# Transposes of q, k and the probabilities by 32x32 turns on VectorE and a DRAM round trip, in place of TensorE

**Trace summary.** The page is one execution under the profiler, slowest core; times in us unless marked ns, Lnnn a source line. Parts: engine busy times, 40 slices in busy tenths (PEclk is TensorE's granted clock), DMA queues, the critical chain, the costliest instruction groups (busy, mean ns, idle before and its releaser), DMA issues.

```text
span 1768.1 us, 30942 instructions
## 1 busy us (share of the span) xinstructions
PE 1732.8 (98%) x10690; PEld 1545.3 (87%) x10690; DVE 1144.4 (65%) x2460; ACT 889.0 (50%) x2667; POOL 657.1 (37%) x621
## 2 busy tenths in 40 slices
PE   6999999999999999999999999999999997999998
PEld 5999999999999999899999999999999995888886
DVE  6666666666666666666666666666656568787786
ACT  5555555555555555555555555555555554222231
POOL 6444444444444444444444444444444442000000
PEclk9999999999999999999999999999999998999999
DMA  5222222222132222121322222222121222011000
GB/s 178 82 56 71 59 71 59 71 60 72 60 119 59 71 59 72 46 71 57 119 60 71 59 71 59 72 60 71 60 71 59 71 66 84 1 48 34 14 24 24
DMA packets 88569, 114.61 MB, mean 65 GB/s; under 512 B 8528, under 2 KB 41808, under 8 KB 88528
## 3 DMA queue, kind: packets, MB, share of 16 engines
q1 hardware_dynamic: 88528, 114.07, 21.2%
HBM read 107.75 MB, written 6.29 MB: 65 GB/s over the span
## 4 chain that ended last, share of the span: by engine, by line
PE 96%; DVE 3%; DMA 1%; issue 0%; ACT 0%; POOL 0%; DVEq 0%; SPq 0%; ACTq 0%; POOLq 0%
PE bank L846 27%; PE bank L844 27%; PE bank L845 27%; PE bank L900 6%; PE bank L877 3%; PE bank L890 3%; PE bank L892 2%; PE bank L851 1%; DVE work L684 1%; PE bank L975 0%; DMA y<-in_x 0%; DVE rows L629 0%; DMA raw<-in_L_ffn_w 0%; DVE kvt_lo L691 0%; DVE kvt_lo L543 0%
## 5 line engine op out<-in xcount | busy, mean ns | idle before, releaser
L844 PE MATMUL bank<-w_hi,kvt_hi 128*128 128x256 f32 (+1 forms) x1536 | 510.4, 332 | 3.6 <-DVE kvt_lo L543 1.9
L846 PE MATMUL bank<-w_hi,kvt_lo 128*128 128x256 f32 (+1 forms) x1536 | 491.0, 320 | 0.0
L845 PE MATMUL bank<-w_lo,kvt_hi 128*128 128x256 f32 (+1 forms) x1536 | 489.4, 319 | 0.0
L344 POOL TENSOR_TENSOR w_lo<-raw,w_hi 128x512 fp32r<-128x512 f32 x330 | 416.9, 1291 | 5.3 <-ACT w_hi L388 5.3
L339 POOL TENSOR_TENSOR ssq<-ssq,half 128x4 f32<-128x4 f32 x128 | 129.3, 1010 | 715.9 <-DVE ssq L564 715.8
L844 PEld LDWEIGHTS bank<-w_hi,kvt_hi 128*128 128x128 f32 x1536 | 291.4, 190 | 25.3 <-issue 4.3
L845 PEld LDWEIGHTS bank<-w_lo,kvt_hi 128*128 128x128 f32 x1536 | 291.4, 190 | 21.0
L846 PEld LDWEIGHTS bank<-w_hi,kvt_lo 128*128 128x128 f32 x1536 | 290.6, 189 | 20.4
L419 ACT ACTIVATE work<-bank,nmax 128x128 f32<-128x128 f32 x516 | 183.2, 366 | 147.4 <-DVE nmax L590 147.4
L396 ACT ACTIVATE parts<-bank 128x512 fp32r<-128x512 f32 x130 | 78.0, 600 | 333.7 <-PE bank L877 333.7
L844 PE MATMUL bank<-w_hi,parts 128*128 128x512 f32 x520 | 217.5, 418 | 5.7 <-DVE parts L573 5.7
(11 more groups left out here) (145 smaller groups left out, 3285.7 us busy)
## 6 DMA issues: line engine op xcount, KB each, us to landing
raw<-in_L_xattn_Wq SPq DMA_DIRECT2D x128, 256.0 KB, 2.9
raw<-in_L_xattn_Wo SPq DMA_DIRECT2D x128, 256.0 KB, 2.7
raw<-in_L_xattn_Wk SPq DMA_DIRECT2D x64, 128.0 KB, 2.3
raw<-in_L_xattn_Wv SPq DMA_DIRECT2D x64, 128.0 KB, 2.4
raw<-in_L_ffn_w SPq DMA_DIRECT2D x22, 256.0 KB, 2.8
y<-in_x SPq DMA_DIRECT2D x4, 1024.0 KB, 5.1
rows<-in_x SPq DMA_DIRECT2D x16, 256.0 KB, 3.1
rows<-in_ctx SPq DMA_DIRECT2D x16, 256.0 KB, 3.5
```

Of the source, the lines that this page charges most:

```text
L344: nc.gpsimd.tensor_tensor(w_piece(w_lo, par, j), raw[:, j % RING, :], as_fp32(w_piece(w_hi, par, j)), ALU.subtract).then_inc(w_lo_set, 1)
L844: mm(out, a_hi_, b_hi_, start=k == 0, stop=False)
L845: mm(out, a_hi_, b_lo_, start=False, stop=False)
L846: last = mm(out, a_lo_, b_hi_, start=False, stop=k == n - 1)
```

**Timings so far.**

| what | value |
|---|---|
| time, median of 3 runs (lowest to highest) | 1770.2 us (1769.37 to 1770.54) |
| span of the profiled execution | 1768.1 us |
| busy, share of the span: PE, PEld, DVE, ACT, POOL | 98%, 87%, 65%, 50%, 37% |
| chain that ended last, share by engine | PE 96%, DVE 3%, DMA 1% |
| bytes moved by DMA, mean rate, share of 16 engines' time | 114.61 MB, 65 GB/s, 21.2% |
| DVE L568 low part of the turned probabilities, 128x512 | 692 ns, x130 |
| DVE L578 turned k scaled into SBUF, 128x256 | 484 ns, x129 |
| ACT L396 high part of the turned probabilities, 128x512 | 600 ns, x130 |
| ACT L405 turned q copied into SBUF, 128x512 (100 us of steady steps) | 600 ns, x9 |
| ACT L419 exponentials, 128x128, four per step | 366 ns each, and 203 ns for reading each row sum |
| DVE L537 scale and shift SBUF to SBUF, 128x512 | 539 ns |
| POOL L344 low part of a piece of weights, 128x512 | 1291 ns, x330 |

**Reference program.**

```python
# x, ctx: (32, 64, 512) f32; 32 heads, 8 kv heads, head size 128
def _L0_xattn_ref(latents, context, Wq, Wk, Wv, Wo, q_norm_w, k_norm_w):
    kv = concatenate([context, latents], axis=1)                   # 128 keys per batch element
    q = (latents @ Wq).reshape(bsz, q_len, 32, 128).transpose(0, 2, 1, 3)
    k = (kv @ Wk).reshape(bsz, kv_len, 8, 128).transpose(0, 2, 1, 3)
    v = (kv @ Wv).reshape(bsz, kv_len, 8, 128).transpose(0, 2, 1, 3)
    q, k = rms_norm(q, q_norm_w), rms_norm(k, k_norm_w)
    qg = q.reshape(bsz, 8, 4, q_len, 128)
    scores = einsum('bhgqd,bhkd->bhgqk', qg, k) / sqrt(128)
    probs = softmax(scores)
    out = einsum('bhgqk,bhkd->bhgqd', probs, v)                    # back to (bsz, q_len, 4096)
    return out @ Wo

x = x + tanh(g_xattn[0]) * _L0_xattn_ref(layernorm(x), ctx, Wq, Wk, Wv, Wo, q_norm_w, k_norm_w)
x = x + tanh(g_ffn[0]) * _L0_ffn_ref(layernorm(x), ...)            # 3 experts, top 2; not touched by the change
```

**Change tried.** The ten transposes per step leave TensorE. VectorE turns the four 32x32 blocks in each row of blocks (`V.transpose`) of q, k and the probabilities, SyncE stores the result to a scratch tensor in DRAM by one transfer, and four transfers (one for each 32 partitions) gather the blocks back to where a 128x128 transpose has them. The weight of k's norm is multiplied in before the turn, by two instructions in place of one. The high part of the turned probabilities moves from ScalarE to VectorE and the low part from VectorE to GpSimd; ScalarE no longer copies the turned q, nor VectorE the turned k. The scores of a step are computed two steps after its projections (one before), and its output three (two before). v has four buffers (two before). `project_o` does its high products ahead of waiting for the low part. SyncE's list of issues is rewritten step by step, so that the round trips lie between the loads of the weights.

```diff
-SPLITS = [(0, 1, 2), (3, 4, 5), (6, 7), (8, 9)]
+SPLITS = [((0, 8), (0, 9), (1, 0)), ((1, 1), (1, 2), (1, 3)), ((1, 4), (1, 5)), ((1, 6), (1, 7))]
+LAG = 3
+QW = GRP * 32
+BW = QW + NB * 32
...
 # SyncE
+            def qk_blocks_out(i):
+                sp.wait_ge(qk_blocked, i * 64 + 128)
+                sp.wait_ge(qk_in, i * 64 + 128)
+                sp.dma_start(qk_dram.rearrange("i h j n -> (i h) j n"), qk_blk[:, :, :]).then_inc(qk_out, 16)
+            def qk_turned_in(m):
+                sp.wait_ge(s_done, m + 2)
+                sp.wait_ge(qk_out, m * 16 + 32)
+                for k in range(4):
+                    sp.dma_start(qk_T[k * 32:(k + 1) * 32, :, :], qk_dram[:, :, k, :].rearrange("i h n -> h i n")).then_inc(qk_in, 16)
+            def p_blocks_out(m):
+                sp.wait_ge(p_blocked, m * 64 + 192)
+                sp.wait_ge(p_in, m * 64 + 192)
+                sp.dma_start(p_dram.rearrange("g h j n -> (g h) j n"), p_blk[:, :, :]).then_inc(p_out, 16)
+            def p_turned_in(m):
+                sp.wait_ge(p_out, m * 16 + 64)
+                sp.wait_ge(pTlo_set, m + 3)
+                for k in range(4):
+                    sp.dma_start(p_T[k * 32:(k + 1) * 32, :, :], p_dram[:, :, k, :].rearrange("g h n -> h g n")).then_inc(p_in, 16)
+            def iteration(it, first=False, last=False, done_of=None):
+                for s in range(STEPS):
+                    i = it * STEPS + s
+                    if not (first and s == 0):
+                        qk_turned_in(i - 1)
+                    p_blocks_out(i - 2)
+                    ... # the step's two to three pieces of weights, rows of x and ctx
+                    p_turned_in(i - 2)
+                    qk_blocks_out(i)
...
 # GpSimd
+            def p_low(m):
+                pool.wait_ge(pThi_set, m + 4)
+                nc.gpsimd.tensor_tensor(pT_lo[:, :, :].rearrange("p b (g s) -> p b g s", g=GRP), turned_p,
+                                        as_fp32(pT_hi[:, :, :]).rearrange("p b (g s) -> p b g s", g=GRP), ALU.subtract).then_inc(pTlo_set, 1)
...
 # ScalarE, one step
-                    p_high(i - 2)
+                    softmax(i - 2)
                     q_part(i)
-                    for j in SPLITS[s % CELLS]:
-                        high_piece(it * 2 + s // CELLS + 1, j, 1 - s // CELLS)
-                    o_high(i - 2)
-                    q_turned(i - 1)
+                    for ahead, j in SPLITS[s % CELLS][:2]:
+                        high_piece(it * 2 + s // CELLS + ahead, j, (s // CELLS + ahead) % 2)
+                    o_high(i - LAG)
                     kv_part(i, s)
-                    softmax(i - 1)
+                    for ahead, j in SPLITS[s % CELLS][2:]:
+                        high_piece(it * 2 + s // CELLS + ahead, j, (s // CELLS + ahead) % 2)
...
 # VectorE
+            def block_q(i):
+                dve.wait_ge(qk_out, i * 16 + 16)
+                dve.wait_ge(q_set, i + 2)
+                V.transpose(qk_blk[:, :, 0:QW].rearrange("p j (g t) -> p j g t", g=GRP),
+                            qhat[:, :, :].rearrange("p g (j h) -> p j g h", j=4)).then_inc(qk_blocked, 32)
-            def p_low(m):
-                dve.wait_ge(pThi_set, m + 3)
-                V.tensor_tensor(pT_lo[:, :, :].rearrange("p b r -> p (b r)"), ps_tp[:, :],
-                                as_fp32(pT_hi[:, :, :]).rearrange("p b r -> p (b r)"), ALU.subtract).then_inc(pTlo_set, 1)
+            def p_high(m):
+                dve.wait_ge(p_in, m * 64 + 256)
+                V.tensor_copy(pT_hi[:, :, :].rearrange("p b (g s) -> p b g s", g=GRP), turned_p).then_inc(pThi_set, 1)
-            def k_turned(m):
-                dve.wait_ge(tqk_done, m + 2)
-                V.tensor_scalar(kT[:, :, :].rearrange("p b k -> p (b k)"), ps_tk[:, 0:NB * HD], kw, None, ALU.mult).then_inc(kT_set, 1)
             def scale_k(i):
-                V.tensor_tensor(khat[:, :, :], kv[:, :, 0, :], ssk[:, 2, :].unsqueeze(2).to_broadcast([P, NB, HD]),
-                                ALU.mult).then_inc(k_set, 1)
+                for b in range(NB):
+                    last = V.scalar_tensor_tensor(khat[:, b, :], kv[:, b, 0, :], ssk[:, 2, b:b + 1], kw[:, :], ALU.mult, ALU.mult)
+                last.then_inc(k_set, 1)
+            def block_k(i):
+                dve.wait_ge(k_set, i + 2)
+                V.transpose(qk_blk[:, :, QW:BW].rearrange("p j (b t) -> p j b t", b=NB),
+                            khat[:, :, :].rearrange("p b (j h) -> p j b h", j=4)).then_inc(qk_blocked, 32)
+            def block_p(m):
+                dve.wait_ge(p_out, m * 16 + 48)
+                dve.wait_ge(p_set, m + 3)
+                V.transpose(p_blk[:, :, :].rearrange("p j (r t) -> p j r t", r=GRP),
+                            prob[:, :, :].rearrange("p r (j k) -> p j r k", j=4)).then_inc(p_blocked, 64)
...
 # VectorE, one step
-                    p_low(i - 2)
-                    sum_q(i)
-                    k_turned(i - 1)
-                    scale_q(i, s)
-                    o_low(i - 2)
-                    k_sum_v_low(i, s)
-                    row_max(i - 1)
-                    scale_k(i)
-                    normalise(i - 1)
-                    add_y(i - 2, (s - 2) % CELLS)
+                    row_max(i - 2)
+                    p_high(i - LAG)
+                    normalise(i - 2)
+                    block_p(i - 2)
+                    sum_q(i)
+                    o_low(i - LAG)
+                    scale_q(i)
+                    block_q(i)
+                    k_sum_v_low(i, s)
+                    scale_k(i)
+                    block_k(i)
+                    add_y(i - LAG, (s - LAG) % CELLS)
...
 # TensorE
-            def turn_p(m):
-                pe.wait_ge(p_set, m + 3)
-                for r in range(GRP):
-                    last = nc.tensor.transpose(ps_tp[:, r * P:(r + 1) * P], prob[:, r, :], ident)
-                last.then_inc(tp_done, 1)
-            def turn_qk(m, s):
-                for g in range(GRP):
-                    nc.tensor.transpose(ps_tq[:, g * P:(g + 1) * P], qhat[:, s % 2, g, :], ident)
-                for b in range(NB):
-                    last = nc.tensor.transpose(ps_tk[:, b * P:(b + 1) * P], khat[:, b, :], ident)
-                last.then_inc(tqk_done, 1)
             def scores(m):
-                pe.wait_ge(qT_set, m + 2)
-                pe.wait_ge(kT_set, m + 2)
+                pe.wait_ge(qk_in, m * 64 + 192)
+                pe.wait_ge(exp_set, m + 3)
                 for r in range(GRP):
...
 # TensorE, one step
+                            scores(i - 2)
                             pe.wait_ge(q_set, i + 1)
-                            project_q(i - 2, kpar, cell, wpar).then_inc(q_done, 1)
+                            project_q(kpar, cell, wpar).then_inc(q_done, 1)
                             project_kv(0, kpar, cell, wpar)
-                            weigh_v(i - 2, s)
-                            turn_qk(i - 1, s - 1)
+                            weigh_v(i - LAG, (s + 1) % 4)
                             project_kv(1, kpar, cell, wpar).then_inc(kv_done, 1)
-                            scores(i - 1)
-                            project_o(i - 2, wpar if cell >= 2 else 1 - wpar)
+                            project_o(i - LAG, wpar if cell >= LAG else 1 - wpar)
...
+    args.append(nc.dram_tensor("qk_scratch", (4, 32, 4, BW), mybir.dt.float32, kind="Internal").ap())
+    args.append(nc.dram_tensor("p_scratch", (4, 32, 4, QW), mybir.dt.float32, kind="Internal").ap())
```

More of the change, by code:

```diff
@@ L69, in flamingo_block @@
         rows3 = sb("rows3", [P, 3 * D])
-        work = sb("work", [P, 26 * HD])
+        work = sb("work", [P, 36 * HD])
         at = [0]
@@ L75, in part @@
             return work[:, at[0] - k * HD:at[0]]
-        qhat = part(2 * GRP).rearrange("p (k g d) -> p k g d", k=2, g=GRP)
+        qhat = part(GRP).rearrange("p (g d) -> p g d", g=GRP)
         khat = part(NB).rearrange("p (b d) -> p b d", b=NB)
-        qT = part(GRP).rearrange("p (b g s) -> p b g s", b=NB, g=GRP)
-        kT = part(NB).rearrange("p (b k) -> p b k", b=NB)
+        qk_blk = part(6).rearrange("p (j n) -> p j n", j=4)
+        qk_T = part(6).rearrange("p (i n) -> p i n", i=4)
+        sqk = part(NB).rearrange("p (b d) -> p b d", b=NB)
+        sq = part(GRP).rearrange("p (g d) -> p g d", g=GRP)
         prob = part(GRP).rearrange("p (r k) -> p r k", r=GRP)
-        sq = part(GRP).rearrange("p (g d) -> p g d", g=GRP)
+        p_blk = part(GRP).rearrange("p (j n) -> p j n", j=4)
+        p_T = part(GRP).rearrange("p (g n) -> p g n", g=GRP)
         first_xn = [rows3[:, 2 * D:], rows3[:, 0:D], rows3[:, D:2 * D], sq[:, :, :].rearrange("p g d -> p (g d)")]
[L85 to L90, removed]
+        parts = sb("parts", [P, 8 * PIECE], f32r)
+        v_hi, v_lo = (parts[:, i * 2 * PIECE:(i + 1) * 2 * PIECE].rearrange("p (k b d) -> p k b d", k=4, b=NB) for i in (0, 1))
```

(191 more changed lines are left out.)

118 lines of the change are left out of this document (58 added, 60 removed).

**Outcome.** The kernel now needs 1.8% more time.

The changed kernel takes 1801.81 us (1800.46 to 1802.44) against 1769.78 us before (medians of four executions each): a ratio of 1.018, with a 95% interval of 1.017 to 1.020. It is slower by 32 us, where 88 us less in the steps and 12 us more at their end had been forecast.

A forecast was written before the change was run, and what follows sets the result against it. TensorE was taken to bound the steps before, VectorE's loop of about 10.4 us after. 128 x (11.09 - 10.4) = 88 us less and 12 more gave about 1694 us; predicted 1692, range 1640 to 1765, faster with 0.82.

The forecast's parts named there:

- 88 us less in the steps: 128 attention steps: each was to shrink from 11.09 to about 10.4 us, 88 us less in all.
- 12 us more at their end: End of the attention: two DRAM round trips lie bare, about 12 us more.
- That TensorE bounded the steps before, and what its ten transposes cost: Attention steps: TensorE busy 598.3 of 600 us; removing transposes of 1.10 us leaves 9.99 of 11.09 us a step.
- VectorE's order: VectorE in each step: some 8.2 us of work plus about 2.2 us of waits, a loop of about 10.4 us.
- the turns: VectorE in each step: three turns, priced like elementwise rows of their size at 0.69, 0.69 and about 0.48 us.
- the high part: VectorE in each step: it gains a high part of the probabilities, some 0.54 us.
- the split scaling of k: VectorE in each step: splitting k's scaling adds about 0.12 us.
- The four exponentials: After the row maximum: VectorE waits for four exponentials of 0.57 us, of which it can fill about 0.6 us.
- the wait for GpSimd: VectorE in each step: waits for two power steps on GpSimd, about 2.2 us together with the exponentials.
- both keep slack: ScalarE falls by 1.2 us and GpSimd gains 1.3 us a step; both were to keep slack.
- the strongest rival: SyncE's order: probabilities' gathers land late, VectorE stalls, about 11.5 us a step, 1835 us; slower overall had chance 0.15.
- The rate that was forecast: Round trips in the steps: about 1.3 MB a step added to 0.77 MB, roughly 0.2 TB/s.

**Why the prediction was wrong.**

**The main cause.** The kernel became slower by 1.8% because a loop of waits through VectorE, ScalarE and GpSimd took the place of TensorE as the bound and kept the gain, and because one step more is finished behind the loop of steps. Most steps took 11.06 us, against 11.09 before, although TensorE's work for one had shrunk to 9.99 us; disturbed steps got longer. The loop goes from the row maximum on VectorE through the exponentials, the square and a high piece of weights on ScalarE, then two low pieces of weights (2.54 us) and the power for q (1.01 us) on GpSimd, to the scaling of q on VectorE and through its list to the next row maximum. With the powers put ahead of all but one low piece, and nothing else touched, the kernel took 1717.3 us instead of 1801.8, and undisturbed steps 9.96 to 10.07 us. The order of GpSimd's list cost 84.5 us, more than the whole loss of 32 us.

**That TensorE bounded the steps before, and what its ten transposes cost (1.10 of 11.09 us):** right. Freed of the loop, undisturbed steps took 9.96 to 10.07 us, with TensorE busy throughout.

**That VectorE's order would make a loop of about 10.4 us** (8.2 us of work and 2.2 of waits for the exponentials and for two powers on GpSimd)**:** here the prediction failed. Its prices of the work were near: the turns took 0.71, 0.71 and 0.45 us (0.69, 0.69 and 0.48 were forecast), the high part 0.42 (0.54), the split scaling of k 0.61 in all (0.54). With the powers ahead VectorE was busy 459.8 of 600 us, 8.2 us of a mean step of 10.67. The four exponentials were priced too high, at four times 0.57 us: they start 0.35 us apart and are done after 1.5 us in all, because reading one row sum runs beside the next exponential. The step that failed is the wait for GpSimd: half a microsecond of the 2.2 was left for both powers, as if it answered at once, with "both keep slack" read from busy time. GpSimd was busy just 335 of 600 us, yet q's request arrived behind two pieces of 1.3 us each, the first of which had to wait for ScalarE. The diff showed this order, and the profile before the 1.3 us. VectorE's own list is no longer than about 10 us: that is the step that the same list gave with the powers ahead.

**Two places that looked like the cause and were not.** The add of q's epsilon on VectorE, 128x4 elements, grew from 0.17 to 1.16 us: it ran while GpSimd worked on its pieces, and ended with them. Left out, it brought 18 us and not 128 x 1.0; VectorE's wait for the power grew by 115 us instead (over 112 steps). What is lengthened on an engine that would have waited anyway is not the loss. Nor was it enough to have q's power first: with GpSimd's list in the order of the kernel before (q's power, all pieces, k's power) the kernel took 1848.1 us, since the loop then went through k's power, behind up to 3.79 us of pieces (VectorE's wait for it rose from 47.7 to 102.5 us). Before the change the same order did not show: TensorE, busy 598 of 600 us at 11.09 us a step, was the slower.

**The round trips as the way to the slower side:** the strongest rival was that gathers queue behind weight pieces and VectorE stalls at the high part of the probabilities, at 11.5 us a step. The mechanism exists but was small: VectorE waited 17 us for them over the steps, and with a quarter of the bytes the kernel took 1792.5 us, 9 us less. It was hidden by the loop: with the powers ahead, the same wait rose to 44.7 us, and moving a quarter of the bytes then took off 36 us (1680.9 against 1717.3). The rate that was forecast, roughly 0.2 TB/s, was right: 183 GB/s in the steps.

**About 12 us more at the end of the attention:** near in size, 15.2 us, but two bare round trips, the way given, are not what the trace shows. Behind the loop three steps are finished where it had been two. TensorE's longest wait there, 8.4 us for the low part of the probabilities of the last step but one, did not end with their round trip: their last gather was issued by 1484.3 us, and gathers there landed within 2.5 us, but VectorE came to their high part, behind other entries of its list, at 1493.16 us. How much of the 15.2 us a better order there would bring was not run. The term of the sum that failed is the steps: 88 us less were forecast, 15.5 us more came.

**What to carry to other kernels.**

Slack on a helper engine is a matter of where a request lands in its list, not of its busy share: follow each request from the engine that issues it, through everything that stands ahead of the answer, back to the next request, and compare that loop with the bound that is to be removed. When a change takes work off the bounding engine, do that for every loop that the old bound had hidden; here short answers (0.7 to 1.0 us) belonged ahead of long work (1.3 us a piece) that was needed only later. A long instruction in the profile is a suspect only if what follows it would not have waited anyway.

**What the runs showed of the hardware.**

An add on VectorE of 128x4 elements from SBUF to SBUF took 0.17 us while GpSimd was waiting and 1.19 us while GpSimd ran its subtractions (734.74 to 735.93, the pieces ending at 735.90). With the powers put ahead, GpSimd mostly waited for the add, and in the same kernel otherwise its median fell back to 0.17 us (least, median, most of 128, in ns):

```profile
L654 DVE TENSOR_SCALAR ssq<-ssq x128: 169/170/1160, 29.3 to 1385.7; 128x4 f32<-128x4 f32 x128
```

The Trainium skill, "SBUF — State Buffer", section "Who interferes with whom", says that a `tensor_scalar` can run in a mode that takes a pair of ports which VectorE shares with GpSimd, when its operands meet the conditions, and that whichever engine issues first then holds the pair for its whole instruction while the other is blocked. The trace agrees with the blocking, even for so small an operation; that the add ran in that mode no run here shows.

A gather of 96 KB in rows of 768 bytes landed 2.2 us after its issue and one of 64 KB in rows of 512 bytes after 2.7 us (medians), where the 256 KB pieces of weights took 2.8 to 3.7 us. What had not been priced is SyncE's time to issue: the four gathers of a trip took 1.73 to 1.75 us of its list in most steps, and up to 3.63 in some. Its timeline in the changed kernel, in the step shown above:

```profile
729.58 0.34 SPq L279 DMA_DIRECT2D qk_scratch<-work  x1
731.91 1.73 SPq L285 DMA_DIRECT2D work<-qk_scratch  x4
734.16 0.34 SPq L290 DMA_DIRECT2D p_scratch<-work  x1
...
736.22 1.75 SPq L296 DMA_DIRECT2D work<-p_scratch  x4
```

What this cost the kernel no run shows.
